# Causal attention of a four-layer kernel: two heads in 64-row tiles, the mask on VectorE and GpSimd, batches written out

### What does this kernel compute?

```python
# first attention: 16 heads of width 16, causal
x = layernorm(x)
q = (x @ Wq.T).reshape(B, T, 16, 16).transpose(0, 2, 1, 3)   # k, v alike
att = einsum('bhtd,bhsd->bhts', q, k) / sqrt(16)
att = att + triu(full((T, T), finfo.min), k=1)
z = einsum('bhts,bhsd->bhtd', softmax(att), v)
x = x0 + z.transpose(0, 2, 1, 3).reshape(B, T, D) @ Wo.T
# then: a feed-forward layer with ternary weights (scale = mean |W|),
# a second attention (one head, no mask), and a mixture of 16 experts
```

### Which lines change?

Both heads' keys are copied to one tile `kk`, by ScalarE alone; `ka`, `kb`, their zeros and VectorE's copy go. Each head's score product takes its own 64 rows of the array. The mask products go. For the row maximum VectorE adds a mask tile `causal` and takes the maximum in one instruction for each head (negated, by a minimum). For the other orientation exp runs on the unmasked scores, and GpSimd then sets the future part of the diagonal block to zero with one affine_select; the value product waits for that. `pt` has four buffers instead of three. The three ternary scales of batch 0 move into GpSimd's list of selects, and the loop over batches becomes a Python loop.

```diff
-TURN_READS = {"turn_k": 2, "turn_q": 1, "turn_shifted_q": 1, "turn_out": 1}
+TURN_READS = {"turn_k": 1, "turn_q": 1, "turn_shifted_q": 1, "turn_out": 1}
...
-        ka = sb("ka", [P, 4, T], F32R)
-        kb = sb("kb", [P, 4, T], F32R)
+        kk = sb("kk", [P, 4, T], F32R)
         qv = sb("qv", [P, 4 * T], F32R)
-        pt = sb("pt", [P, 3, 2, T])
+        pt = sb("pt", [P, N_PT, 2, T])
...
-            with sp.Fori(0, B - 1) as b:
+            for b in range(B - 1):
                 batch(b, True)
...
+            def future_keys(b, first):
+
+                for event in ORDER:
+                    kind, p, u = event
+                    if kind != "scoreT":
+                        continue
+                    n = TJ * p + u
+                    diagonal = pt[:, n % N_PT, :, 0:P]
+                    pool.wait_ge(exp_done, b * 32 + n + 1)
+                    pool.affine_select(out=diagonal, in_=diagonal, compare_op=ALU.is_ge, fill=0.0, base=0,
+                                       pattern=[[0, 2], [1, P]], channel_multiplier=-1).then_inc(causal_done, 1)
+                    if first and event in ABS_AT:
+                        ternary_scale(ABS_AT.index(event))
...
             pads()
             prepare_weights()
+            future_keys(0, True)
             pool.wait_ge(bias_loaded, 64)
-            with pool.Fori(0, B - 1) as b:
+            for b in range(B - 1):
                 rest(b, True)
+                future_keys(b + 1, False)
             rest(B - 1, False)
...
-                        dve.tensor_reduce(negm[:, p % 2, u], ps[:, 2 * s:2 * s + 2, 0:P * (u + 1)], X, ALU.max,
-                                          negate=True).then_inc(max_done, 1)
+                        w = P * (u + 1)
+                        for h in range(2):
+                            part = dve.tensor_tensor_reduce(ps[:, 2 * s + h, 0:w], ps[:, 2 * s + h, 0:w], causal[:, T - w:T],
+                                                            -1.0, 3.0e38, ALU.add, ALU.min,
+                                                            negm[:, p % 2, u, h:h + 1])
+                        part.then_inc(max_done, 1)
...
-                        if n >= 3:
-                            act.wait_ge(pv_done, b * 32 + n - 2)
-                        act.activation(pt[:, n % 3, :, 0:w], ps[:, 2 * s:2 * s + 2, 0:w], ACT.Exp,
+                        if n >= N_PT:
+                            act.wait_ge(pv_done, b * 32 + n - N_PT + 1)
+                        act.activation(pt[:, n % N_PT, :, 0:w], ps[:, 2 * s:2 * s + 2, 0:w], ACT.Exp,
                                        scale=0.25).then_inc(exp_done, 1)
...
-                        for h, keys in enumerate((ka, kb)):
+                        for h in range(2):
+                            rows = slice(HS * h, HS * (h + 1))
                             if kind == "score":
-                                w, d = P * (u + 1), P * u
-                                pe.matmul(ps[:, 2 * s + h, 0:w], q1[:, p % 2, P * u:P * (u + 1)],
-                                          keys[:, p % 4, 0:w], start=True, stop=False)
-                                mm = pe.matmul(ps[:, 2 * s + h, d:d + P], identb[:], mask_q[:],
-                                               start=False, stop=True)
+                                w = P * (u + 1)
+                                mm = pe.matmul(ps[:, 2 * s + h, 0:w], q1[rows, p % 2, P * u:P * (u + 1)],
+                                               kk[rows, p % 4, 0:w], start=True, stop=True)
                             else:
                                 w = T - P * u
-                                pe.matmul(ps[:, 2 * s + h, 0:w], keys[:, p % 4, P * u:P * (u + 1)],
-                                          q2[:, p % 2, P * u:T], start=True, stop=False)
-                                mm = pe.matmul(ps[:, 2 * s + h, 0:P], identb[:], mask_k[:],
-                                               start=False, stop=True)
+                                mm = pe.matmul(ps[:, 2 * s + h, 0:w], kk[rows, p % 4, P * u:P * (u + 1)],
+                                               q2[rows, p % 2, P * u:T], start=True, stop=True)
...
-                        pe.wait_ge(exp_done, b * 32 + n + 1)
+                        pe.wait_ge(causal_done, b * 32 + n + 1)
```

More of the change, by code:

```diff
@@ L49 @@
 LAG = 2
+N_PT = 4
 T_BANK, PO_BANK = 6, 7
@@ L202, in layers @@
         bo = sb("bo", [P, D])
-        identb = sb("identb", [P, P], BF16)
-        mask_q = sb("mask_q", [P, P], BF16)
-        mask_k = sb("mask_k", [P, P], BF16)
+        causal = sb("causal", [P, T])
         epsc = sb("epsc", [P, TJ])
@@ L297, in layers @@
         exp_done = sem("exp_done")
+        causal_done = sem("causal_done")
         pv_done = sem("pv_done")
@@ L337, in layers @@
         elog_done = sem("elog_done")
-        N_CONSTS = 13
+        N_CONSTS = 9
         block = ctx.enter_context(nc.Block())
@@ L409, in _ @@
             pool.memset(ident[:], 0.0).then_inc(const_zero, 1)
-            pool.memset(identb[:], 0.0).then_inc(const_zero, 1)
-            pool.memset(mask_q[:], 0.0).then_inc(const_zero, 1)
-            pool.memset(mask_k[:], 0.0).then_inc(const_zero, 1)
+            pool.memset(causal[:], 0.0).then_inc(const_zero, 1)
             pool.memset(epsc[:], EPS).then_inc(consts, 1)
             pool.memset(halfc[:], -0.5).then_inc(consts, 1)
[L415 to L420, removed]
+            pool.wait_ge(const_zero, 2)
+            pool.affine_select(out=ident[:], in_=ident[:], compare_op=ALU.not_equal, fill=1.0, base=0,
                                pattern=[[-1, P]], channel_multiplier=1).then_inc(consts, 1)
-            pool.affine_select(out=mask_k[:], in_=mask_k[:], compare_op=ALU.is_ge, fill=NEG, base=0,
-                               pattern=[[1, P]], channel_multiplier=-1).then_inc(consts, 1)
+            pool.affine_select(out=causal[:, T - P:T], in_=causal[:, T - P:T], compare_op=ALU.is_ge, fill=NEG, base=0,
+                               pattern=[[-1, P]], channel_multiplier=1).then_inc(consts, 1)
             pool.wait_ge(consts, 2)
@@ L427, in _ @@
             pool.memset(vh[:, :, :, HD + 1:32], 0.0).then_inc(consts, 1)
[L429 to L433, removed]
             pool.memset(score[:, :, NE:LOGIT_PAD], NEG).then_inc(consts, 1)
@@ L445, in prepare_weights, with ternary_scale @@
                     pool.tensor_tensor(w[:, 1], staged(n), w[:, 0].bitcast(F32), ALU.subtract).then_inc(split_end, 1)
-                for k in range(3):
+            def ternary_scale(k):
                     pool.wait_ge(abs_summed, k + 1)
@@ L464, in prepare_weights @@
                                        ALU.is_lt, ALU.mult).then_inc(below_done, 1)
-                pool.tensor_tensor(tsgd[:], tscale[:, 1:2], tscale[:, 2:3], ALU.mult).then_inc(ternary, 1)
+                    if k == 2:
+                        pool.tensor_tensor(tsgd[:], tscale[:, 1:2], tscale[:, 2:3], ALU.mult).then_inc(ternary, 1)
+            def future_keys(b, first):
[10 more added lines that the diff above has]
+                        ternary_scale(ABS_AT.index(event))
             def pads():
@@ L570, in attention @@
                     kind, p, u = event
[L571 to L578, removed]
+                    if event == NORM3_AT and not first:
+                        low_norm3(b - 1)
+                    if kind == "score":
                         n = TJ * p + u
@@ L743, in _ @@
             dve.wait_ge(bias_loaded, 64)
-            with dve.Fori(0, B - 1) as b:
+            for b in range(B - 1):
                 rest(b, True)
@@ L798, in attention @@
                         if kind == "turn_k":
-                            to = ka[0:P // 2, p % 4]
+                            to = kk[:, p % 4]
                             if p >= 4:
@@ L810, in attention @@
                         act.wait_ge(turned, b * len(TURNS) + TURNS.index(event) + 1)
-                        rows = P // 2 if kind == "turn_k" else P
-                        act.activation(to, ps[0:rows, T_BANK], ACT.Copy).then_inc(turn_read, 1)
+                        act.activation(to, ps[:, T_BANK], ACT.Copy).then_inc(turn_read, 1)
                     elif kind == "scoreT":
@@ L929, in _ @@
             act.wait_ge(bias_loaded, 64)
-            with act.Fori(0, B - 1) as b:
+            for b in range(B - 1):
                 rest(b, True)
@@ L1057, in attention @@
                             mm = pe.matmul(ps[at:at + 32, PO_BANK, P * u:T], vh[:, u, 2 * p + h],
-                                           pt[:, n % 3, h, 0:w], start=u == 0, stop=u == TJ - 1)
+                                           pt[:, n % N_PT, h, 0:w], start=u == 0, stop=u == TJ - 1)
                         mm.then_inc(pv_done, 1)
@@ L1211, in _ @@
             attention(0, True)
-            with pe.Fori(0, B - 1) as b:
+            for b in range(B - 1):
                 rest(b, True)
```

### Where does the old version spend its time?

How to read it: one execution, slowest core, us unless ns; L and a number is a source line. 1 busy time by engine, 2 the same in 40 slices (tenths; PEclk the granted TensorE clock), 3 DMA queues, 4 the chain that set the end, 5 groups by cost and what they waited for, 6 DMA issues and landing times. The chain is left out here.

```text
span 1104.4 us, 15673 instructions
## 1 busy us (share of the span) xinstructions
PE 1000.9 (91%) x5480; PEld 758.9 (69%) x5480; DVE 562.6 (51%) x1133; ACT 490.8 (44%) x809; POOL 302.0 (27%) x281
## 2 busy tenths in 40 slices
PE   5888898899798998888997896989999999999997
PEld 4654687554686664777554784868888888888885
DVE  4575456652466653465653354334444544544544
ACT  3553345454344454444544342334444444444442
POOL 7053141000331000321000402433444433444431
PEclk9898899999899999899999986999999999999999
DMA  4110000100101000101001011563222333222302
GB/s 135 42 40 1 20 1 20 39 1 1 34 1 36 22 1 9 26 1 58 1 1 14 1 58 57 90 161 125 65 77 67 104 104 102 61 80 71 104 1 77
DMA packets 26102, 52.71 MB, mean 48 GB/s; under 512 B 1920, under 2 KB 20992, under 8 KB 22720
## 3 DMA queue, kind: packets, MB, share of 16 engines
q1 hardware_dynamic: 24704, 46.30, 14.4%
q10 hardware_dynamic: 1344, 5.64, 2.1%
HBM read 42.10 MB, written 5.64 MB: 43 GB/s over the span
## 5 line engine op out<-in xcount | busy, mean ns | idle before, releaser
L1315 POOL TENSOR_TENSOR ys<-y,ys 128x512 fp32r<-128x512 f32 x96 | 124.6, 1298 | 239.1 <-ACT ys L1354 239.1
L1440 PE MATMUL ps<-xt,w_odd 128*128 128x512 f32 x576 | 143.8, 399 | 5.0 <-DVE y L1400 5.0
L582 DVE TENSOR_REDUCE negm<-ps 128x2 f32<-128x256 f32 (+3 forms) x128 | 104.3, 822 | 77.4 <-PE ps L1037 76.5
L1440 PE MATMUL ps<-xt,big 128*128 128x512 f32 x576 | 142.1, 397 | 0.7 <-PEq L177 0.7
L1440 PEld LDWEIGHTS ps<-xt,w_odd 128*128 128x128 f32 x576 | 109.1, 190 | 31.7 <-DVE y L1400 5.4
L1440 PEld LDWEIGHTS ps<-xt,big 128*128 128x128 f32 x576 | 110.2, 191 | 25.7 <-issue 1.0
L1394 DVE TENSOR_TENSOR gate<-ps,h 128x512 f32<-128x512 f32 x88 | 60.9, 692 | 123.6 <-ACT h L1342 123.6
L820 ACT ACTIVATE pt<-ps 128x1024 f32<-128x1024 f32 (+3 forms) x128 | 89.2, 703 | 69.0 <-PE ps L1043 68.7
L403 POOL TENSOR_TENSOR vareps<-mv,epsc 128x2 f32<-128x2 f32 x32 | 7.0, 218 | 347.9 <-DVE mv L520 347.9
L1400 DVE TENSOR_TENSOR y<-routing,act_h 128x512 f32<-128x512 f32 x88 | 64.9, 738 | 72.7 <-ACT act_h L1344 64.2
L1354 ACT ACTIVATE ys<-y 128x512 fp32r<-128x512 f32 x96 | 60.9, 634 | 90.6 <-DVE y L1400 84.3
(11 more groups left out here) (179 smaller groups left out, 1810.0 us busy)
## 6 DMA issues: line engine op xcount, KB each, us to landing
routing<-routing_kept SPq DMA_DIRECT2D x22, 1024.0 KB
wstage<-w_in SPq DMA_DIRECT2D x36, 256.0 KB, 3.0
xt<-xt ACTq DMA_DIRECT2D x4, 1024.0 KB, 4.7
xin<-x_in SPq DMA_DIRECT2D x4, 512.0 KB, 4.3
x_kept<-xres SPq DMA_DIRECT2D x4, 512.0 KB, 2.9
x<-x_kept SPq DMA_DIRECT2D x1, 2048.0 KB, 27.5
out<-x SPq DMA_DIRECT2D x4, 512.0 KB, 3.5
stage<-wqkv_in SPq DMA_DIRECT2D x2, 768.0 KB, 4.7
```

The costliest lines, as they stand in the source:

```text
L582: dve.tensor_reduce(negm[:, p % 2, u], ps[:, 2 * s:2 * s + 2, 0:P * (u + 1)], X, ALU.max, negate=True).then_inc(max_done, 1)
L1315: pool.tensor_tensor(ys[:, n % 4, 1], y[:, n % 2], ys[:, n % 4, 0].bitcast(F32), ALU.subtract)\
L1440: mm = pe.matmul(ps[:, 3 * r + k], w13s[slot][:, l, k, kh, P * s:P * (s + 1)], xt4[:, 2 * KH * c + KH * q + kh], start=i == 0, stop=i == l ...
```

### How long did it take before?

| | |
|---|---|
| time, median of 3 (lowest to highest) | 1107.28 us (1105.92 to 1108.5) |
| span of the profiled execution | 1104.4 us |
| busy: PE, DVE, ACT, POOL | 91%, 51%, 44%, 27% |
| 360 to 437 us (attention of batch 2, 77 us): PE, DVE, ACT, POOL busy | 72.52, 38.83, 36.75, 0.00 us |
| mask products (L1037 and L1043), 256 each | 58.4 and 57.7 us, overlapping others |
| row maximum of a pair's tile (L582), 128x1024, 128x768, 128x512, 128x256 | 1222, 956, 683, 425 ns |
| `kb` copy (L575), 32 times | 695 ns |
| exp (L820), 128x1024 / 128x256 | 1026 / 385 ns |
| a VectorE tensor_tensor that reads PSUM, 128x512 (L1394) | 692 ns |

### What was predicted before the run?

It took TensorE, never resting in the steady attention loop, as the bound: 1107.3 - 52 (four batches' gain) + 39 (scales in batch 0) + 2 (clock) - 4 (written-out loop) = 1092 us, 8 times in 10 between 1066 and 1114.

### Did it help?

Change in run time: +2.1%.

| | before | after |
|---|---|---|
| time, median (lowest to highest) | 1107.86 us (1105.92 to 1108.5) | 1130.05 us (1128.65 to 1133.39) |
| ratio to before, 95% interval | | 1.0212 (1.0192 to 1.0232) |
| span of the profiled execution | 1104.4 us | 1126.9 us |
| first residual sum (xres<-ps,xin) of batch 0, 1, 2, 3 starts at | 120.6, 278.7, 439.1, 599.4 us | 172.7, 323.2, 473.5, 623.7 us |

The kernel is 2.1% slower. The last row of the table says where: batch 0 reaches the end of its first attention 52.1 us later, and the three batches behind it take 150.5, 150.3 and 150.2 us from one such point to the next instead of 158.1, 160.4 and 160.3, which is 9.3 us less on average. 52.1 less 27.8 is 24.3 us at the last of them; the span ended 22.5 us later. Of the 52.1 us, 1.0 us lies ahead of the attention, whose first transposes start at 27.7 instead of 26.7 us.

The account below looks back on a forecast made before the run.

Parts of the forecast that it names:

- the mechanism that makes it slower: Batch 0's attention: selects queue behind the ternary scales on GpSimd, TensorE can go on for 2 to 3 us only; 39 us.
- each ternary scale occupies GpSimd for 15.6 us, three times 13 us is 39 us: Batch 0, GpSimd: each scale runs from 45.35 to 60.93, selects queue behind it; 39 us added in all.
- The clock: Batch 0: the clock falls in the holes where TensorE waits, adding some 2 us.
- The gain of batch 0: Batch 0's attention: the same 13 us saving as every batch, part of 52 us in four.
- writing out: Loop over batches: written-out batches give back an estimated 4 us of register work.
- the forecast's own pair of 7.1 us: Steady attention loop: a pair of heads falls from 8.6 us to 7.1 us, 13 us a batch.
- The select: Between exp and value product: GpSimd's select plus hand-over gives about 0.7 us a pair back; TensorE starts waiting for ScalarE's copies.
- The row tiles: Score products on TensorE: if the two 64-row tiles run side by side, about 1.3 us more goes per pair.
- the gone mask products: Attention loop on TensorE: without 16 mask products a pair saves about 1.8 us.
- The strongest way to the other side: Tiles don't overlap, select latency eats half the mask saving: 8 us a batch, first batch's 41 outweigh 32; about 1114 us.

### Why was the prediction wrong?

The prediction said 1092 us (1066 to 1114), faster; the kernel takes 1130.05 us. It saw the mechanism that makes it slower, and gave it too small a price; it also booked too much gain for all four batches.

**The main cause.** In batch 0 the three ternary scales of the next layer run on GpSimd in the middle of the selects that the value products wait for. Each opens a hole of 21 to 23 us in which TensorE waits 18 to 20 us, 56.9 us in all. With the mask of batch 0 alone put back as a product, so that GpSimd has no selects there, the kernel took 1081.4 us instead of 1130.05, and batch 0's attention ended at 120.0 instead of 172.7 us, where the kernel before ends it (120.6). That is more than the whole loss.

**The step that failed: "each ternary scale occupies GpSimd for 15.6 us, three times 13 us is 39 us".** I counted from the start of the all-reduce, the sum over partitions of a scale. The trace of before has 5.8 us of idle time ahead of the second and third all-reduce, put down to "issue", and the first one hid it behind its wait for ScalarE. In the changed kernel these 5.6 to 6.2 us stand in the hole: 21 us, not 15.6. TensorE's three waits are 56.9 us where 39 were booked. With the all-reduce replaced by a copy the time fell to 1090.6 us and batch 0's attention was 39.8 us shorter, 13.3 us for each scale: the idle time around that one instruction is nearly four fifths of the 51.1 us that batch 0's attention grew by.

**The clock was booked with 2 us.** In each hole the granted clock fell to 0.50, the lower of its two levels, after TensorE had stood idle, and between 60 and 70 us TensorE did 6.5 us of work at it; four products that take 0.84 us elsewhere took 1.50. At half the rate that is some 3 us for the first hole, an estimate from those two rows.

**The gain of batch 0 was small.** I booked 13 us for it as for every batch. But the scales need 21 us each on GpSimd, one behind the other, and VectorE can't pass them: in the kernel before already a small cast of the row maxima (0.17 us elsewhere) takes 2.5 to 4.8 us in batch 0, three times, and ends with GpSimd's comparison. With all selects left out these casts take 4.6 to 6.0 us, the last comparison ends at 102.3 us instead of 104.0, and the attention at 118.1 instead of 120.6. So GpSimd was in batch 0's way before the change too. Batch 0 was booked at 39 + 2 - 13 = 28 us longer and came out 52.1 us longer: 24 of the 38 us by which the forecast missed. How these 24 us divide between longer holes, clock and missing gain isn't shown, because a hole also hides the time in which the scales held VectorE before.

**The other batches gave less than booked, by terms that were wrong both ways.** Booked were 13 us each and a little for writing out, together 14.3; measured were 9.3 on average, so that the three fell 15 us short together. The 13 us don't follow from the forecast's own pair of 7.1 us either: eight times 1.5 us is 12. Writing out gave more than I thought: alone it made the kernel before 6.2 us faster, 2.3 us in each of those batches. The select cost 0.84 us a pair, 6.7 us a batch, against 0.7 us a pair in the forecast. The row tiles were priced at 1.3 us a pair and are worth 0.4: with the products over full rows the batches grow by 3.2 us only. The tiles do run side by side (two 512-column products in 0.29 instead of 0.52 us), but a change from the transposes to 64-row tiles costs 0.18 us and the way back 0.15 us beyond what the tiles save, which the sum left out. What remains, 9.3 - 2.3 - 3.2 + 6.7 = 10.5 us a batch, 1.3 us a pair, is the gone mask products (booked with 1.8) together with VectorE's exchanged work and the fourth buffer of `pt`; no run took these apart, and the sum assumes that the single effects add up.

**The strongest way to the other side** (tiles that don't overlap, 8 us a batch left, 1114 us) was near the measured 9.3 us a batch, though the tiles do overlap. What carried the time beyond it is batch 0, which it priced at the same 41 us.

Open: why GpSimd stands idle for 5.6 to 6.2 us ahead of an all-reduce and some 7 us behind it, and what the change would bring with the scales at another place of GpSimd's list; no run tried it.

### What carries over to other kernels?

An engine that has been off the path can carry slow odd jobs for nothing; as soon as a per-tile step of the main chain is put on it, each of those jobs can stall the chain for nearly its full length, idle time before it included (here 18 to 20 of 21 to 23 us), and here the clock of the idle TensorE fell as well. Before such a step is moved, list everything that engine does in that stretch, from the end of the instruction ahead to the start of the one behind. And a stage that is held by something else, here by the scales in batch 0, can give little of the gain of its steady twin: 2.5 us with all selects left out, where the later batches gained some 14 besides the written-out loop.

### What did the runs show of the hardware?

- A partition_all_reduce that shows as 0.4 us (1.5 us in two cases) keeps GpSimd for 13 to 15 us: 5.6 to 6.2 us idle ahead, where no other wait hides them, and 6.7 to 7.7 us behind it, in all six kernels that have it. With a copy in its place the idle time was gone.
- A VectorE cast of 128x8, 0.17 us elsewhere, that starts while GpSimd compares 2048 columns (7.2 us) ends only with the comparison: 4.62, 6.03 and 4.92 us in the run without selects, each ending 0.04 us behind it. The row maximum over PSUM took its usual 0.73 us in the same stretch.
- Two products in 64-row tiles with different rows and PSUM banks run side by side: 0.29 us for two of 512 columns, against 0.52 us over full rows. From 128x128 transposes into such tiles it takes 0.18 us more than into full rows.
- A granted clock that had fallen to 0.50 in a hole still stood there over the next 6.5 us of TensorE's work.
